# A two-layer graph network: histogram batches dealt anew, one-row transfers on two engines

**Profiler page.** The page is one execution under the profiler, slowest core; times in us unless marked ns, Lnnn a source line. Parts: engine busy times, 40 slices in busy tenths (PEclk is TensorE's granted clock), DMA queues, the critical chain, the costliest instruction groups (busy, mean ns, idle before and its releaser), DMA issues.

```text
span 3601.6 us, 52990 instructions
## 1 busy us (share of the span) xinstructions
PE 3108.2 (86%) x15547; PEld 2704.1 (75%) x15547; DVE 2676.4 (74%) x4913; ACT 1012.7 (28%) x605; POOL 2670.7 (74%) x2833
## 2 busy tenths in 40 slices
PE   5899999999999999994059999999999999999900
PEld 5788888888888888883048888888888888888700
DVE  6888888888888888886457767676767677676733
ACT  2122222222222222220123333333333333333310
POOL 7777777777777777775767777777777777777766
PEclk8999999999999999996579999999999999999955
DMA  4222222222222222222122322323232323232321
GB/s 98 44 67 43 66 43 43 66 43 66 43 43 66 43 66 43 54 52 61 36 63 61 102 61 75 87 71 91 61 101 61 101 60 101 61 81 63 68 63 39
DMA packets 128256, 230.12 MB, mean 64 GB/s; under 512 B 62713, under 2 KB 109108, under 8 KB 118501
## 3 DMA queue, kind: packets, MB, share of 16 engines
q0 software_dynamic: 90112, 69.39, 13.6%
q1 hardware_dynamic: 37798, 158.65, 12.2%
q10 hardware_dynamic: 190, 0.59, 0.1%
HBM read 139.31 MB, written 89.11 MB: 63 GB/s over the span
## 4 chain that ended last, share of the span: by engine, by line
PE 19%; DVE 17%; issue 8%; POOL 5%; ACT 3%; DMA 1%; DVEq 0%; ACTq 0%; POOLq 0%
PE ps_c L851 19%; DVE scan L1098 8%; POOL rows_sb L772 5%; DVE rows_sb L1125 3%; DVE rows_sb L1145 3%; ACT node_wide L606 2%; DVE ps_t L1120 1%; DVE gath L1187 1%; ACT ps_t L637 0%; ACT ps_hist L637 0%; POOL gath L701 0%; DVE mask L1134 0%; DVE gath L1151 0%; DMA rows_sb<-scan_rows,end_sb 0%; DVE spread L1330 0%
## 5 line engine op out<-in xcount | busy, mean ns | idle before, releaser
L851 PE MATMUL ps_c<-table,node_wide 128*128 128x480 f32 (+1 forms) x13680 | 2981.2, 378 | 205.0 <-issue 145.8
L851 PEld LDWEIGHTS ps_c<-table,node_wide 128*128 128x128 f32 x13680 | 2561.6, 190 | 579.4 <-issue 151.6
L701 POOL DMA_INDIRECT gath<-c_rows,idx x1292 | 1224.8, 948 | 416.6 <-issue 392.2
L701 POOL DMA_INDIRECT gath<-x_rows,idx x1292 | 1219.8, 944 | 411.6 <-issue 392.9
L606 ACT ACTIVATE node_wide<-rows_sb 128x2560 fp32r<-128x2560 bf16 (+1 forms) x348 | 803.2, 2309 | 2192.9 <-DVE rows_sb L1125 2192.9
L1145 DVE TENSOR_TENSOR rows_sb<-ps_c,mask 128x960 f32<-128x960 f32 (+1 forms) x348 | 394.6, 1134 | 630.8 <-PE ps_c L851 615.1
L1098 DVE TENSOR_TENSOR_SCAN scan<-ps_t,scan,gath 128x64 f32<-128x64 f32 (+1 forms) x2496 | 610.1, 325 | 3.1 <-ACT gath L641 1.8
L1125 DVE TENSOR_TENSOR rows_sb<-ps_t,threshold 128x2560 bf16<-128x2560 int16 (+1 forms) x348 | 510.9, 1468 | 12.1
L1151 DVE TENSOR_REDUCE gath<-rows_sb 128x96 f32<-128x960 f32 (+1 forms) x348 | 395.3, 1136 | 12.0
L1052 DVE TENSOR_TENSOR hot_both<-ps_t,dst_lo 128x1024 bf16<-128x1024 f32 x208 | 251.7, 1210 | 3.5 <-PE ps_hist L838 3.5
L772 POOL DMA_INDIRECT rows_sb<-scan_rows,end_sb x196 | 185.0, 944 | 62.0 <-issue 59.1
(11 more groups left out here) (125 smaller groups left out, 417.4 us busy)
## 6 DMA issues: line engine op xcount, KB each, us to landing
scan_rows<-scan SPq DMA_DIRECT2D x50, 1536.0 KB
spread<-edge_attr SPq DMA_DIRECT2D x24, 1536.0 KB
gath<-c_rows SPq DMA_DIRECT2D x1408, 0.2 KB
gath<-x_rows SPq DMA_DIRECT2D x1408, 0.2 KB
gath<-c_rows,idx POOLq DMA_INDIRECT x1292
gath<-x_rows,idx POOLq DMA_INDIRECT x1292
srcs<-src_key SPq DMA_DIRECT2D x37, 448.0 KB, 4.3
srcs<-src_key SPq DMA_DIRECT2D x12, 416.0 KB, 4.3
```

The source lines that it names most:

```text
L701: pool.indirect_dma_start(gath[:, slot, t * D:(t + 1) * D], None, table, bass.IndirectOffsetOnAxis(ap=idx[:, slot, t:t + 1], axis=0),).the ...
L851: mm = pe.matmul(made if R_OF[j] < R else acc[ring][:, g, :], node_wide[:, ring, j, g, :], table[:, part, j * W_ROW:j * W_ROW + R_OF[j] * ...
```

**Old kernel.**

| what | value |
|---|---|
| median time | 3600.82 us |
| profiled execution: own time / span | 3603.35 us / 3601.6 us |
| mean granted clock of TensorE | 0.934 |
| TensorE matmul busy | 3108.2 us (86%) |
| VectorE busy | 2676.4 us (74%) |
| GpSimd busy | 2670.7 us (74%) |
| ScalarE busy | 1012.7 us (28%) |
| indirect gathers of one layer | 1292, mean 948 ns busy |
| one-row transfers of one layer | 1408, all issued by SyncE |

**Computes.**

```python
def _L0_gnn_ref(h, theta_w, theta_b, phi_w, phi_b, src, dst):
    phi_all = h @ phi_w.T + phi_b
    diff = h[dst] - h[src]
    e = diff @ theta_w.T + theta_b + phi_all[src]
    out = jax.ops.segment_max(e, dst, num_segments=12500)
    return jnp.where(jnp.isneginf(out), 0.0, out)

def _L1_gnn_ref(node_feat, edge_feat, src, dst, eps):
    m = jax.nn.relu(node_feat[src] + edge_feat)
    neigh = jax.ops.segment_sum(m, dst, num_segments=12500)
    return (1.0 + eps[0]) * node_feat + neigh

x = _layernorm(x + _L0_gnn_ref(x, ...), axis=-1)
x = _layernorm(x + _L1_gnn_ref(x, edge_attr_48, src, dst, eps), axis=-1)
```

**Change tried.** Four things are changed. The batches of the odd chunks of layer 0 stand behind groups 1 to 4, two to each; the histogram is 112 by 112 in place of 98 by 128. In the loops the first step of every chunk is brought by one-row transfers, rows 0 to 95 issued by SyncE and 96 to 127 by ScalarE, eight behind each of four widening copies; GpSimd then issues 99 gathers a pair in layer 0 (100 before) and 98 in layer 1 (99). The last chunk of 8 steps has a place of its own in the slot, so its indices are loaded with those of the second tail chunk and it doesn't wait for a scan. The first tail chunk of layer 0 picks 14 steps in place of 8. In the preamble the node products are kept before the picked steps' keys are made.

```diff
-    BATCHES_OF = [(), (0,), (1, 2), (3, 4), (5,), (6, 7), ()]
+    TAIL_OFF = [0, 0, 0, 40]
+    LOW = 112
+    HI = NP // LOW
+    BATCHES_OF = [[(), (0,), (1, 2), (3, 4), (5,), (6, 7), ()], [(), (0, 1), (2, 3), (4, 5), (6, 7), (), ()]]
-    TAIL_PICKED = [[8, 8], [PICKED, 8]]
+    TAIL_PICKED = [[PICKED, 8], [PICKED, 8]]
...
             def widen_own(layer, pair, slot):
 
                 for i in range(2, picked_groups(layer, pair, slot)):
+                    if i == 3 and not isinstance(pair, int):
+
+                        act.wait_ge(act_row_at_loaded, pair * 32 + (32 * layer * (PAIRS - 1) - 16 * (1 - slot)))
+                        act.wait_ge(scanned, at(layer, pair, slot) - 1)
                     widen(group_number(layer, pair, slot) + i, side(layer, pair, slot, i), group_size(layer, pair, slot, i))
+                    if not isinstance(pair, int):
+                        if i == 2:
+                            load_row_at(layer, pair, slot)
+                        else:
+                            bring_rows(layer, pair, slot, (i - 3) * ACT_AT_ONCE)
...
-                        gather(layer, pair, slot, T - picked_steps(layer, pair, slot), t_first=1 - slot)
+                        gather(layer, pair, slot, T - picked_steps(layer, pair, slot), t_first=1)
...
-                pool.wait_ge(idx_loaded[slot], rounds(layer, pair) * 16)
-                if not first:
+                j = tail_number(pair, slot)
+                pool.wait_ge(idx_loaded[slot], rounds(layer, pair) * 16 + (16 if j == 1 else 0))
+                if not first and j != 3:
                     pool.wait_ge(scanned, at(layer, pair, slot) - 1)
...
-            for i in range(0, P, AT_ONCE):
-                    sp.load(row_regs, row_at[0:1, i:i + AT_ONCE])
+                for i in range(0, SP_ROWS, SP_AT_ONCE):
+                    _, starts = nc.values_load_multi_w_load_instructions(
+                        row_at[0:1, i:i + SP_AT_ONCE], engines=[mybir.EngineType.SP], min_val=0,
+                        max_val=(N - 1) * ROW_BYTES,
```

More of the change, by code:

```diff
@@ L22, in gnn_resnorm @@
     FROM_X = 32
+    TAIL_OFF = [0, 0, 0, 40]
+    assert TAIL[1] <= TAIL_OFF[3] and TAIL_OFF[3] + TAIL[3] <= T
     assert 0 < TAIL[1] <= T and LAST > MAIN * T and CHUNKS % 2 == 0
@@ L72, in gnn_resnorm @@
     ROUND = 12582912.0
-    AT_ONCE = 16
+    SP_ROWS = 96
+    SP_AT_ONCE, ACT_AT_ONCE = 32, 8
     ROW_BYTES = 4 * D
+    assert (GROUPS - 3) * ACT_AT_ONCE == P - SP_ROWS
     Q_STEPS = 10
@@ L189, in gnn_resnorm @@
         fix = sb("fix", [P, D], fp32)
[L191 to L194, removed]
+        count, has_h = (diag[0:HI, h, 0:LOW] for h in range(2))
+        total, end_f = (hot_both[0:HI, h * P:h * P + LOW] for h in range(2))
+        end_i = lane_i[0:HI, 0:LOW]
+        row_at = sb("row_at", [1, SP_ROWS], i32)
+        act_row_at = sb("act_row_at", [1, P - SP_ROWS], i32)
         at_src = hot_both[0:MAIN, 0:P].bitcast(i32)
@@ L250, in gnn_resnorm @@
         row_at_loaded = sem("row_at_loaded")
-        rows_gathered = [sem(f"rows_gathered{of}") for of in range(2)]
+        act_row_at_loaded = sem("act_row_at_loaded")
+        rows_gathered = [[sem(f"rows_gathered{of}{s}") for s in range(2)] for of in range(2)]
+        act_rows_gathered = [[sem(f"act_rows_gathered{of}{s}") for s in range(2)] for of in range(2)]
         edge_moved = sem("edge_moved")
@@ L311, in rows_done @@
         def rows_done(layer, pair, slot):
-            rows_of = [[n - m for n, m in zip(TAIL, TAIL_PICKED[of] + [0, 0])] for of in range(2)]
+            rows_of = [[n - m for n, m in zip(TAIL, TAIL_PICKED[of] + [0, TAIL[3]])] for of in range(2)]
             all_tail = sum(rows_of[0][slot::2])
@@ L316, in rows_done @@
             first = [T if (of, slot) == (0, 0) else pooled[of] for of in range(2)]
-            main = [(PAIRS - 1) * (pooled[of] - (1 - slot)) for of in range(2)]
+            main = [(PAIRS - 1) * (pooled[of] - 1) for of in range(2)]
             start = layer * (first[0] + main[0] + all_tail) + first[layer] - (0 if slot else FROM_X)
@@ L322, in rows_done @@
             if not isinstance(pair, int):
-                return pair * (16 * (pooled[layer] - (1 - slot))) + 16 * start
-            return 16 * (start + pair * (pooled[layer] - (1 - slot)))
+                return pair * (16 * (pooled[layer] - 1)) + 16 * start
+            return 16 * (start + pair * (pooled[layer] - 1))
         def picked_steps(layer, pair, slot):
@@ L360, in picked_from, with chunk_off @@
             return TAIL[1] - TAIL_PICKED[layer][1] if tail_number(pair, slot) == 1 else T - PICKED_OF[layer][slot]
+        def chunk_off(pair, slot):
+            j = tail_number(pair, slot)
+            return 0 if j is None else TAIL_OFF[j]
         PIECES = T * D // BANK
@@ L392, in load_idx @@
             def load_idx(layer, pair, slot, t0, n):
-                sp.dma_start(idx[:, slot, 0:n], src[:, bass.ds(t0, n)]).then_inc(idx_loaded[slot], 16)
+                off = chunk_off(pair, slot)
+                sp.dma_start(idx[:, slot, off:off + n], src[:, bass.ds(t0, n)]).then_inc(idx_loaded[slot], 16)
             load_idx(0, 0, 0, 0, T)
@@ L440, in load_srcs, with load_row_at, bring_rows @@
                 sp.dma_start(srcs[:, slot, 0:n], key_all[:, bass.ds(start, n)]).then_inc(srcs_loaded[slot], 16)
[L442 to L447, removed]
-                for i in range(0, P, AT_ONCE):
-                    sp.load(row_regs, row_at[0:1, i:i + AT_ONCE])
[L451 to L454, removed]
+            def load_row_at(pair, slot):
+                sp.dma_start(row_at[:, :], at_dram[bass.ds(pair * 2 + slot, 1), 0:SP_ROWS]).then_inc(row_at_loaded, 16)
+            def bring_rows(layer, slot):
+                for i in range(0, SP_ROWS, SP_AT_ONCE):
+                    _, starts = nc.values_load_multi_w_load_instructions(
+                        row_at[0:1, i:i + SP_AT_ONCE], engines=[mybir.EngineType.SP], min_val=0,
+                        max_val=(N - 1) * ROW_BYTES,
+                        skip_runtime_bounds_check_because="src is below the number of nodes")
+                    for k, start in enumerate(starts):
+                        sp.dma_start(gath[i + k:i + k + 1, slot, 0:D].bitcast(u8),
+                                     row_bytes[layer][:, bass.ds(start, ROW_BYTES)]).then_inc(rows_gathered[layer][slot], 16)
             def load_edges(slot, t0):
@@ L492, in _ @@
                 load_idx(0, pair, slot, t0, n)
+                if tail_number(pair, slot) == 1:
+                    load_idx(0, *tail_chunks[3])
                 if tail_number(pair, slot) < 2:
@@ L502, in _ @@
             sp.dma_start(has_sb[:, :], has_tiles).then_inc(ends_back, 16)
[L504 to L507, removed]
+            sp.wait_ge(scanned, at(0, *tail_chunks[3][:2]) - 1)
+            store(1, *chunks_end[3])
             store_last(0)
@@ L524, in _, with load_tail_edges @@
                     load_idx(1, pair, slot, pair * (2 * T) + slot * T, T)
-                    if slot == 0:
-                        load_row_at(pair)
+                    load_row_at(pair, slot)
                     load_srcs(1, pair, slot)
-                    if slot == 0:
-                        sp.wait_ge(row_at_loaded, pair * 16 + 1 * 16 * (PAIRS - 1))
+                    sp.wait_ge(row_at_loaded, pair * 32 + (32 * 1 * (PAIRS - 1) - 16 * (1 - slot)))
                     store(slot, pair * (2 * T) + (slot - 2) * T, T)
                     load_edges(slot, pair * (2 * T) + slot * T)
-                    if slot == 0:
-                        bring_rows(1)
-            for pair, slot, t0, n in tail_chunks:
+                    bring_rows(1, slot)
+            def load_tail_edges(pair, slot, t0, n):
+                off = chunk_off(pair, slot) * D
+                for part in (FULL_LOW, FULL_HIGH):
+                    sp.dma_start(edge[part, slot, off:off + n * D], edge_full[part, t0 * D:(t0 + n) * D])\
+                      .then_inc(edge_loaded[slot], 16)
+                if t0 < LAST:
+                    m = min(LAST - t0, n)
+                    sp.dma_start(edge[P - 1:P, slot, off:off + m * D], edge_last[:, t0 * D:(t0 + m) * D])\
+                      .then_inc(edge_loaded[slot], 16)
+            for pair, slot, t0, n in tail_chunks[:3]:
                 sp.wait_ge(scanned, at(1, pair, slot) - 1)
                 load_idx(1, pair, slot, t0, n)
+                if tail_number(pair, slot) == 1:
+                    load_idx(1, *tail_chunks[3])
                 if tail_number(pair, slot) < 2:
@@ L541, in _ @@
                 sp.wait_ge(edge_pad, slot + 1)
[L542 to L548, removed]
+                load_tail_edges(pair, slot, t0, n)
+                if tail_number(pair, slot) == 1:
+                    load_tail_edges(*tail_chunks[3])
+            sp.wait_ge(scanned, at(1, *tail_chunks[3][:2]) - 1)
+            store(1, *chunks_end[3])
             store_last(1)
@@ L607, in widen, with load_row_at, bring_rows @@
```

(85 more changed lines are left out.)

91 lines of the change are left out of this document (37 added, 54 removed).

**Outcome.** New time over old: 0.9956, so close to no change.

The kernel after takes 3585.78 us (5 runs, 3584.54 to 3587.91) against 3601.09 us (5 runs) of the kernel before: a ratio of 0.9956 (95% interval 0.9943 to 0.9968), 15.3 us less. The page of the kernel after: busy time and share of each engine, then TensorE's matmuls with the node table and GpSimd's gathers of layer 0.

A forecast was written before the change was run, and what follows sets the result against it. TensorE paced layer 0's loop and GpSimd would after the change; TensorE, VectorE and ScalarE bound layer 1's in turn. 3,601 - 40 (loop) - 5 (start) - 2 (layer two) = 3,554, called 3,560 us for remaining waits, range 3,535 to 3,595.

The forecast's parts named there:

- the second layer's loop: Loop of layer 1: bound by TensorE, VectorE and ScalarE in turn, so one gather fewer wins nothing.
- the loop of layer 0: Eleven pairs of layer 0, each 3.7 us shorter than 127.3 us, were to win 40 us.
- the end of layer 0: GpSimd's 19.15 us wait goes, but six more picked steps on TensorE take most back: net 0.
- the start: Before the loop: making the node products ahead of the picked steps' keys saves some 5 us.
- That removes the waits: Odd chunks of layer 0: batches behind groups 1 to 4 end TensorE's waits of 1.42 and 1.36 us.
- GpSimd becomes the pace: Loop of layer 0: with 99 gathers, GpSimd's floor of 123.6 us a pair sets the pace.
- TensorE's own work: Loop of layer 0: without waits and slower matmuls, TensorE's floor is near 123 us a pair.
- About 1.5 us of slower matmuls: Odd chunk of layer 0: 120 matmuls took 27.21 us at a lower clock; the new deal removes about 1.5 us.
- Layer 1: Second layer: its loop wins nothing; indices loaded early and free slots win about 2 us at its end.
- The price of one-row transfers: SyncE's 96 rows take 46 us and fit a chunk; ScalarE's eight take about 4.4 us, inside 6.15 us idle.
- The histogram neutral: The 112 by 112 histogram was to change the time neither way.

**Why the prediction was wrong.**

The prediction was 3,560 us, 41 us less than before; it became 3,586 us, 15 us less. The direction held, and the second layer's loop held, but three terms of the sum did not: the loop of layer 0 (40 us forecast, 25.8 measured), the end of layer 0 and the start. Below, a pair is two chunks of 64 steps, a group is two picked steps of a chunk (one in the last group of an odd chunk) that TensorE multiplies with 40 matmuls (20), and a batch is eight matmuls of the histogram.

The main cause of the measured gain is the new deal, and in it the granted clock of TensorE in the odd chunks of layer 0. Before, TensorE waited 1.42 and 1.36 us for two histogram batches, one behind the other, and then ran at 0.50 of full speed, 1.2 GHz, for over 3 us in five of the loop's ten odd chunks that have these waits and for over 6 us in the other five; the 120 matmuls that followed took 27.2 or 28.1 us in place of 25.75. With the batches behind groups 1 to 4 the waits stand apart, the clock stays at 1.00, and all 120 take 25.75 us. The slow stretches had cost 21.3 us over the ten chunks. With only this deal put back, the kernel took 1.0005 of the time before, and the gain was gone; with only this deal added to the kernel before, it took 0.9961, as much as the whole change gained. Of the loop's 25.8 us the deal is 16.6 us when it alone is taken out of the kernel after, and 21.4 us when it alone is put into the kernel before; about 2.5 us of the difference between the two is that the slow stretches were shorter in the run with the deal taken out than in the kernel before. Of the other 4 us of the loop the histogram has 2.5 us in the profile, and the rest was not separated.

- **"That removes the waits", and GpSimd becomes the pace at 123.6 us a pair: wrong.** This is the step that failed in the largest term: 11 pairs gave 25.8 us, not 40. The forecast of TensorE's own work, near 123 us a pair, was close: it is busy for 122.5 us. But the waits only moved. TensorE waits 1.38 us for the second of two batches behind group 1, and 1.70 us for ScalarE's widened matrices behind the one-step group, since a group of 4.5 us leaves VectorE and ScalarE too little time to make the next one. That is 3.1 us a pair, against 2.8 us before. So a pair takes 125.5 us, TensorE and its waits set it, and GpSimd's 123.6 us do not matter. With the one-row transfers as before, GpSimd back at 100 gathers, the loop took 1379.5 us against 1378.2, where a pace set by GpSimd would have made it some 13 us longer.
- **"About 1.5 us of slower matmuls": right for the pair it was read from, too low for every other one.** It was 1.4 to 1.5 us in five of the ten odd chunks and 2.3 to 2.4 us in the other five, with 0.4 us more in the second batch. The forecast also took 127.3 us as the length of a pair; the loop's mean was 127.6 us, as the pairs with the longer slow stretch took 128.5. So this term was larger than forecast and hid part of the miss on the waits: without that luck the loop would have given still less than 25.8 us. The Trainium skill, "TensorE: Matmul & The Clock Gate", section "HAM oscillation — how this bites in real kernels", tells of a kernel in which each long wait for a DMA makes the gate halve TensorE's clock, so that the next work starts slow. The trace shows the same slow start, but behind no long wait: here two short ones of 1.42 and 1.36 us, close together, did it, and one of 1.70 us alone did not.
- **The end of layer 0, net 0: wrong; it lost 7 us.** The forecast let GpSimd's wait of 19.15 us before the last eight gathers go and gave most of it back for six more picked steps. Of that wait only 8.4 us came back at the layer's end, since the rest had lain beside scans anyway, and the second tail chunk won 2.2 us. The three more picked groups cost 17.8 us: the first tail chunk took 65.35 us, 47.6 before. (The whole stretch became 4.1 us longer, as the last odd chunk in it won 3.1 us by the new deal.) With eight picked steps put back the kernel took 3570.09 us, 0.9903 of before. The prediction had the three groups at 8.7 us each, 26 us, and set them against the whole 19 us; it should have asked whether anything waited for GpSimd in the first tail chunk. Nothing did: VectorE's scan there waited for no gather in the kernel before, nor with eight picked steps put back (0.19 us), and with 14 GpSimd stood idle for 18.95 us.
- **5 us won at the start: wrong, it lost 4.0.** The products do begin 8 us earlier (16.4 us in place of 24.6), but what follows them on VectorE waits for a DMA of row starts (2.70 us) and for products of gathered rows that came no sooner, so the first picked group's matrices begin at 74.6 us, before at 74.9. And the prediction did not look at the first chunk's own deal, which is part of the change: three batches in place of two stand behind group 1, ahead of the first scan, with a wait of TensorE of 1.77 us; the first scan ends at 125.4 us, 121.4 before. With that chunk's deal put back it ended at 122.1 us, so 3.3 of the 4.0 us are this deal. The kernel then took 0.9946 of the time before, an interval of 0.9929 to 0.9962 that does not exclude 0.9956.
- **Layer 1: loop right, tail small.** 1360.1 and 1360.2 us, with one gather fewer a pair; the early last gathers and what follows give 0.7 us, not 2.
- **The price of one-row transfers: they fit, as forecast, with the sizes off.** 96 rows took SyncE 35.5 to 36.5 us (forecast 46). Eight took ScalarE 2.71 to 4.58 us for the rows, 2.7 to 2.8 in the median (forecast 3.2, and 1.2 for the load of their starts), beside waits that it had anyway. They cost nothing that the ratio shows, and in this kernel they brought nothing either: with the transfers as before the ratio is 0.9948.
- **The histogram neutral: right** within the interval: with 98 by 128 the kernel took 0.9955 of the time before; the spans of the two profiles differ by 3.1 us.

**What to carry to other kernels.**

When a wait of TensorE is moved, ask what stands behind the new place before it is counted as gone, and look at the granted clock in short windows on both sides: here the idle time stayed and the clock gave most of the gain. Read such a cost in several turns of the loop: here it came in two sizes, and the one that was read was the smaller. An engine without gaps is the pace only if another waits for it; count its lead at the end of the stretch, since work taken from it comes out there as idle time. And undo the parts of a bundle one by one: this one held a deal worth 14 to 18 us, a tail that cost 16 us, and transfers that moved nothing beside that tail, though they may be needed without it.

**What the runs showed of the hardware.**

- Two waits of TensorE of 1.42 and 1.36 us, 2.0 us from batch to batch, brought the granted clock to 0.50 for over 3 us in five odd chunks and for over 6 us in five others, with the same waits before both; a single wait of 1.70 us between matmuls without a gap left it at 1.00.
- A one-row transfer of 192 bytes cost SyncE 0.48 us with the starts loaded into registers 16 at a time (61.66 us for 128) and 0.37 us with 32 at a time (35.88 us for 96). Both the loads and the way in which the addresses reach the transfers differ, and which of them gave the 0.11 us was not tried.
- A histogram matmul of 112 by 112 in place of 98 by 128 took two batches from 1.05 to 0.98 us.
